# Two expert layers: sixteen tiles of token sums moved from behind the loop over blocks into its turns

## The diff under test

A table made on VectorE before the loop (`sums`) gives for each block a tile that is due, and the group that it lies in; it counts groups of the first 16 tiles (`EARLY`) as open some blocks (`LAG`, 6 and 3) after the block that completes them. Each loop turn then adds up one tile; where none is due it is a blank tile 25. What of the 16 is left is added up in a loop behind (`catch_up`), and tiles 16 to 24 as before. GpSimd waits for its gathers of the first four groups to land before it goes on, to count them. Output chunks are of eight tiles instead of six, and the first two wait for `catch_up`.

```diff
+EARLY = 4 * GN
+LAG = (6, 3)
...
+    def sums(self, dve, layer):
...
+        link(dve.memset(self.unit[:], 1.0))
+        link(dve.memset(self.done[:, 0:1], 0.0))
+        link(dve.tensor_copy(self.from_[:], k["NEED"][:, 0:groups]))
+        link(dve.tensor_scalar(self.from_[:], self.from_[:], 2.0, float(1 + LAG[layer]), ALU.mult, ALU.add))
+        link(dve.tensor_tensor(self.open[:], count.unsqueeze(1).to_broadcast(shape),
+                               self.from_[:].unsqueeze(2).to_broadcast(shape), ALU.is_ge))
+        link(dve.tensor_reduce(self.most[:], self.open[:].rearrange("o g j -> o j g"), AX.X, ALU.add))
+        link(dve.tensor_scalar(self.most[:], self.most[:], float(GN), None, ALU.mult))
+        link(dve.tensor_tensor_scan(self.done[:, 1:NB + 1], self.unit[:], self.most[:], 0.0, ALU.add, ALU.min))
...
+        link(dve.tensor_scalar(k["DUE"][:], self.tile[:], float(NT), None, ALU.add))
+        link(dve.tensor_scalar(k["DUEGROUP"][:], self.wait[:], 1.0, None, ALU.add))
...
-                for lo in range(0, whole, 6):
-                    hi = min(lo + 6, whole)
-                    sp.wait_ge(x_ready, hi)
+                for lo in range(0, whole, 8):
+                    hi = min(lo + 8, whole)
+                    if hi <= EARLY:
+                        sp.wait_ge(caught, 1)
+                    else:
+                        sp.wait_ge(x_ready, hi - EARLY)
...
+                if g < EARLY // GN:
+                    if not layer:
+                        pool.wait_ge(residual, 1)
+                    for n in range(GN * g, GN * g + GN):
+                        pool.wait_ge(back_in[n], 16 * TOPK * (layer + 1))
+                    pool.sem_inc(gathered, 1)
...
+            def weighted(out, n, j, rows):
+                return dve.scalar_tensor_tensor(out=out, in0=back[:, at(n), j, :], scalar=k["W12"][:, at(n), j],
+                                                in1=rows, op0=ALU.mult, op1=ALU.add)
+
             def step(j, b, i, first, last):
                 half[0] = i + b
+                looped = not isinstance(j, int)
+                if looped:
+                    n, = table_values(nc, mybir.EngineType.DVE, k["DUE"], j, [NT])
+                    group = dve.value_load(k["DUEGROUP"][0:1, at(j)], min_val=1, max_val=EARLY // GN + 1)
+                    dve.wait_ge(gathered, group)
+                    dve.sem_inc(tally, 1)
+                    dve.wait_ge(early_x, j - 1)
+                    dve.sem_inc(tally, 1)
+                    weighted(part[b][:].unsqueeze(1), n, 0, base[:, at(n), :]).then_inc(part_done, 1)
                 copy_turned(j + 1, 1 - b)
+                if looped:
+                    dve.wait_ge(part_done, j - 2)
+                    dve.sem_inc(tally, 1)
+                    weighted(X[:, at(n), :], n, 1, part[b][:].unsqueeze(1)).then_inc(early_x, 1)
                 dve.wait_ge(y_done, j + 1)
                 dve.wait_ge(rest_in[b], 16 * (i + 1))
                 wait_if(dve, y_out[b], 16 * i if not first else 0)
                 for r in range(BR):
                     ins = dve.tensor_tensor(y[b][:, r, :], pY[b][r][:, 0:D], rest[b][:, B2 - G:], ALU.add)
                 ins.then_inc(y_ready, 1)
+                if looped and not layer:
+                    dve.wait_ge(early_x, j)
+                    dve.sem_inc(tally, 1)
+                    dve.bn_stats(ST[:, at(n), :], X[:, at(n), :])
+
+            def catch_up(blocks):
...
+                lo = dve.value_load(k["CATCH"][0:1, 0:1], min_val=0, max_val=NT)
+                hi = dve.value_load(k["CATCH"][0:1, 1:2], min_val=EARLY, max_val=NT + 1)
+                dve.wait_ge(gathered, EARLY // GN + 1)
+                dve.wait_ge(early_x, 2 * blocks)
+                dve.sem_inc(tally, 1)
+                with dve.Fori(0, hi - lo) as c:
...
+                dve.sem_inc(caught, 1)
...
             copy_turned(0, 0)
-            over_blocks(dve, step)
+            order.sums(dve, layer)
+            dve.memset(back[:, NT, :, :], 0.0).then_inc(blank, 1)
+            dve.memset(k["W12"][:, NT, :], 0.0).then_inc(blank, 1)
+            dve.wait_ge(blank, 2)
+            dve.sem_inc(gathered, 1)
+            dve.sem_inc(early_x, 2)
+            blocks = over_blocks(dve, step)
+            catch_up(blocks)
```

More of the change, by code:

```diff
@@ L1686, in _ @@
             link(dve.reciprocal(wsum[:], wsum[:]))
-            link(dve.tensor_tensor(k["W12"][:, :, 0], m1[:], wsum[:], ALU.mult))
-            link(dve.tensor_tensor(k["W12"][:, :, 1], m2[:], wsum[:], ALU.mult))
+            link(dve.tensor_tensor(k["W12"][:, 0:NT, 0], m1[:], wsum[:], ALU.mult))
+            link(dve.tensor_tensor(k["W12"][:, 0:NT, 1], m2[:], wsum[:], ALU.mult))
             for hit in (hit1, hit2):
@@ L1775, in __init__ @@
         self.need, self.need_i = sb("need", [1, NGRP]), sb("need_i", [1, NGRP], I32)
-        self.step, self.diag_ready, self.keys_ready, self.hit_ready, self.rows_done, self.ready = (
+        self.from_, self.open = sb("open_from", [1, EARLY // GN]), sb("open", [1, EARLY // GN, NB])
+        self.most, self.unit, self.done = sb("open_tiles", [1, NB]), sb("unit", [1, NB]), sb("done", [1, NB + 1])
+        self.due, self.tile, self.wait = sb("due", [1, NB]), sb("due_tile", [1, NB]), sb("due_group", [1, NB])
+        self.wait_i, self.steps, self.last = sb("due_group_i", [1, NB], I32), sb("steps", [1, 1]), sb("last", [1, 1])
+        self.all = sb("all_done", [1, 1])
+        self.step, self.diag_ready, self.keys_ready, self.hit_ready, self.rows_done, self.ready, self.sum_step = (
             stack.enter_context(nc.semaphore(tag + what)) for what in
-            ("step", "diag_ready", "keys_ready", "hit_ready", "rows_done", "ready"))
+            ("step", "diag_ready", "keys_ready", "hit_ready", "rows_done", "ready", "sum_step"))
     def vector(self, dve):
@@ L1832, in vector @@
         dve.tensor_scalar(k["NEED"][:], self.need_i[:], 1, None, ALU.arith_shift_right).then_inc(self.ready, 1)
+    def sums(self, dve, layer):
+        k, C = self.k, self.k["C"]
+        link = Chain(dve, self.sum_step)
+        groups = EARLY // GN
+        shape = [1, groups, NB]
+        count = C[0:1, C_COUNT:C_COUNT + NB]
+        link(dve.memset(self.unit[:], 1.0))
[7 more added lines that the diff above has]
+        link(dve.tensor_tensor_scan(self.done[:, 1:NB + 1], self.unit[:], self.most[:], 0.0, ALU.add, ALU.min))
+        before, after = self.done[:, 0:NB], self.done[:, 1:NB + 1]
+        link(dve.tensor_tensor(self.due[:], after, before, ALU.subtract))
+        link(dve.tensor_copy(self.wait_i[:], before))
+        link(dve.tensor_scalar(self.wait_i[:], self.wait_i[:], GN.bit_length() - 1, None, ALU.arith_shift_right))
+        link(dve.tensor_copy(self.wait[:], self.wait_i[:]))
+        link(dve.tensor_scalar(self.wait[:], self.wait[:], 1.0, None, ALU.add))
+        link(dve.tensor_tensor(self.wait[:], self.wait[:], self.due[:], ALU.mult))
+        link(dve.scalar_tensor_tensor(out=self.tile[:], in0=before, scalar=-float(NT), in1=self.due[:], op0=ALU.add,
+                                      op1=ALU.mult))
+        link(dve.tensor_scalar(k["DUE"][:], self.tile[:], float(NT), None, ALU.add))
+        link(dve.tensor_scalar(k["DUEGROUP"][:], self.wait[:], 1.0, None, ALU.add))
+        link(dve.tensor_copy(self.steps[:], k["EPAIRS"][:]))
+        link(dve.tensor_scalar(self.steps[:], self.steps[:], 2.0, None, ALU.mult))
+        link(dve.scalar_tensor_tensor(out=self.due[:], in0=count, scalar=self.steps[:, 0:1], in1=after, op0=ALU.is_le,
+                                      op1=ALU.mult))
+        link(dve.tensor_reduce(self.last[:], self.due[:], AX.X, ALU.max))
+        link(dve.tensor_scalar(self.all[:], self.last[:], float(EARLY), None, ALU.is_ge))
+        link(dve.scalar_tensor_tensor(out=k["CATCH"][:, 0:1], in0=self.all[:], scalar=float(NT - EARLY), in1=self.last[:],
+                                      op0=ALU.mult, op1=ALU.add))
+        link(dve.tensor_scalar(k["CATCH"][:, 1:2], self.all[:], float(NT + 1 - EARLY), float(EARLY), ALU.mult, ALU.add))
@@ L1880, in experts @@
         pack_in = k["PACK_IN"] = [sem(f"pack_in{b}") for b in range(2)]
-        normed = sb("normed", [P, NT, D]) if layer else k["R"][:, 0:NT, :]
+        normed = sb("normed", [P, NT, D]) if layer else k["R"]
+        base = X if layer else k["R"]
         every = None if layer else sb("every", [P, NEXP, G])
@@ L1889, in experts @@
         rest = [sb(f"rest{b}", [P, SIZE - G]) for b in range(2)]
-        back = sb("back", [P, NT, TOPK, D])
+        back = sb("back", [P, NT + 1, TOPK, D])
+        part = [sb(f"part{b}", [P, D]) for b in range(2)]
+        gathered, part_done, early_x, caught = sem("gathered"), sem("part_done"), sem("early_x"), sem("caught")
+        blank, caught_part = sem("blank"), sem("caught_part")
         sums, warm = [sb(f"sum{b}", [P, D]) for b in range(RING)], sb("warm", [P, 1])
@@ L1995, in _ @@
                 whole = N // P
```

(36 more changed lines are left out.)

## What the kernel has to compute

```python
# first expert layer, tokens = layernorm(x); x = x + out
rw, re = jax.lax.top_k(probs, TOP_K)
rw = rw / jnp.maximum(rw.sum(-1, keepdims=True), 1e-12)
out = tokens
for e in range(E):
    h = jax.nn.gelu(tokens @ w1[e] + b1[e], approximate=False)    # 256 hidden
    y = h @ w2[e] + b2[e]
    out = out + combine[:, e:e + 1] * y
...
# second expert layer, xe = layernorm(layernorm(x)) * ln_g + ln_b; x = x + out
h = jax.nn.gelu(jnp.einsum('end,edh->enh', xe, W1) + b1[:, None, :], approximate=False)  # 1024 hidden
y = jnp.einsum('enh,ehd->end', h, W2) + b2[:, None, :]
out = (weights[:, :, None] * sel).sum(axis=1)     # sel: y of the token's two experts
```

## The kernel as it stood

| | |
|---|---|
| median of 3 runs | 2950.78 us (2949.67 to 2956.08) |
| profiled execution, its own time | 2945.86 us |
| its span in the trace | 2944.0 us |
| PE (TensorE) busy | 2146.8 us, 73% |
| DVE (VectorE) busy | 1453.0 us, 49% |
| ACT (ScalarE) busy | 1259.9 us, 43% |
| POOL (GpSimd) busy | 767.9 us, 26% |
| first expert layer, from the first normalised tile to its last statistics | 1631.7 to 1905.8 us |
| second expert layer, its end | 2944.0 us |

### Profiler output for the unedited kernel

One profiled execution on the slowest core, in us unless ns is written; L12 is line 12 of the kernel. 1 busy time (PEld: TensorE's weight loads), 2 busy tenths in 40 slices (PEclk: granted clock), 3 DMA queues, 4 the chain that ended last, 5 costly groups with the idle time before them and its releaser, 6 DMA issues. The chain is left out here.

```text
span 2944.0 us, 50350 instructions
## 1 busy us (share of the span) xinstructions
PE 2146.8 (73%) x10909; PEld 1707.9 (58%) x10910; DVE 1453.0 (49%) x3074; ACT 1259.9 (43%) x2553; POOL 767.9 (26%) x771
## 2 busy tenths in 40 slices
PE   2788884666767767677997067398879843999995
PEld 1344452445555555555886056288878842888884
DVE  7799873556666656667344322545522451111113
ACT  1799923455555555552223023144554630222221
POOL 0000013455555555532000633252022015002013
PEclk9999996888988888999996588699989956999997
DMA  5422223555555555531000345243233204555554
GB/s 209 174 75 75 75 86 109 141 143 141 145 148 149 145 145 138 145 99 38 1 0 0 142 128 150 83 121 95 84 108 105 87 16 167 199 194 202 197 199 143
DMA packets 184057, 353.62 MB, mean 120 GB/s; under 512 B 55474, under 2 KB 138871, under 8 KB 179255
## 3 DMA queue, kind: packets, MB, share of 16 engines
q1 hardware_dynamic: 130584, 199.44, 20.5%
q0 software_dynamic: 45520, 145.80, 17.4%
q10 hardware_dynamic: 7888, 7.60, 0.8%
HBM read 275.27 MB, written 77.47 MB: 120 GB/s over the span
## 5 line engine op out<-in xcount | busy, mean ns | idle before, releaser
L864 POOL DMA_INDIRECT kv_pair<-kv,gather_idx x448 | 432.2, 965 | 400.6 <-DVE R_kept L874 243.4
L966 PE MATMUL p_edge_q<-QX_kept,onehot_turned 128*128 x904 | 302.1, 464 | 258.2 <-ACT onehot_turned L929 174.3
L966 PEld LDWEIGHTS p_edge_q<-QX_kept,onehot_turned 128*128 128x128 f32 x904 | 183.0, 220 | 358.7 <-issue 330.7
L2118 ACT ACTIVATE experts_hidden<-experts_p_hidden,experts_pack 128x256 f32<-128x256 f32 x290 | 134.6, 473 | 468.0 <-PE experts_p_hidden L2159 351.0
L2538 PE MATMUL gnn_p<-gnn_y_high,gnn_counts_wide 128*128 128x256 f32 (+1 forms) x1250 | 313.6, 291 | 4.5 <-ACT gnn_counts_wide L2294 2.8
L2159 PE MATMUL experts_p_hidden<-experts_turned,experts_pack 128*128 128x256 f32 x1160 | 277.0, 395 | 42.3 <-issue 22.6
L2538 PE MATMUL gnn_p<-gnn_y_low,gnn_counts_wide 128*128 128x256 f32 (+1 forms) x1250 | 307.6, 286 | 0.0
L2168 PE MATMUL experts_p_y<-experts_pack,experts_hidden 128*128 128x256 f32 x1160 | 268.5, 387 | 20.7 <-issue 16.8
L2159 PEld LDWEIGHTS experts_p_hidden<-experts_turned,experts_pack 128*128 128x128 f32 x1160 | 229.0, 198 | 80.6 <-issue 30.2
L974 PE MATMUL p_sums<-R_kept 128*128 128x265 f32 x896 | 269.3, 428 | 0.0
L2168 PEld LDWEIGHTS experts_p_y<-experts_pack,experts_hidden 128*128 128x128 f32 x1160 | 219.0, 193 | 53.1 <-issue 18.9
(11 more groups left out here) (421 smaller groups left out, 3487.2 us busy)
## 6 DMA issues: line engine op xcount, KB each, us to landing
experts_pack<-experts SPq DMA_DIRECT2D x29, 2052.0 KB
gnn_counts<-adj SPq DMA_DIRECT2D x400, 104.0 KB, 2.2
adj<-adj_counts SPq DMA_DIRECT2D x100, 208.0 KB, 1.9
experts_rows<-slots_in SPq DMA_DIRECT2D x60, 256.0 KB
experts_rest<-experts SPq DMA_DIRECT2D x59, 130.0 KB
slots_out<-experts_y ACTq DMA_DIRECT2D x29, 256.0 KB
slots_out<-experts_y SPq DMA_DIRECT2D x29, 256.0 KB
kv_pair<-kv,gather_idx POOLq DMA_INDIRECT x448
```

The costliest lines, as they stand in the source:

```text
L864: pool.indirect_dma_start(kv[r][:, j, :], None, a["kv"], bass.IndirectOffsetOnAxis(ap=idx[r][:, j:j + 1], axis=0)).then_inc(kv_in[r], 16)
L966: mm = pe.matmul(pQ[q][:, j, 0:QW], oht[q][:, j, :], QX[:, at(w), :].squeeze(1), start=True, stop=True)
L2118: act.activation(hid[b][:, h, :], pH[h % NH][:, 0:BT], ACT.Gelu, bias=pack[b][:, B1 + h:B1 + h + 1]).then_inc(gelu_done, 1)
```

## Expected

It took ScalarE with TensorE to set the first layer's 4.03 us block, with VectorE at or slightly over it after the change. Sum: 2950.8 + 6 + 1 - 1 + 0 = 2957 us, 2947 to 2973 in 8 of 10 cases.

## On the chip

The edit hardly moved the run time (+0.37%).

| | before | after |
|---|---|---|
| median | 2950.17 us (42 runs, 2934.39 to 2962.45) | 2960.89 us (42 runs, 2948.36 to 2971.29) |
| ratio | | 1.0037, 95% interval 1.0027 to 1.0046 |
| profiled execution, span | 2944.0 us | 2959.2 us |
| DVE (VectorE) busy | 1453.0 us | 1488.6 us |
| POOL (GpSimd) busy | 767.9 us | 762.3 us |

The change costs 10.7 us. In what follows a stage is the difference of two start times in a trace; the tail of a layer is the stretch from its last y addition (bias into y, VectorE) to its last weighted sum, and a gap is GpSimd's idle time ahead of the first gather of a group of four tiles.

A forecast was written before the change was run, and what follows sets the result against it.

The forecast's parts named there:

- its largest term: First expert layer's loop: VectorE stands slightly over the 4.03 us block, about 6 us more over 26 blocks.
- the term set at zero: Second layer: 14 us blocks hide the added work; output stores and GpSimd's wait move the end about 1 us either way.
- The first layer's loop: First expert layer: 1.38 us of sums and statistics plus 1 to 1.8 us overhead overfill VectorE's 2.6 us; about 6 us.
- the 0.3 us over the pace in each of 26 blocks: First layer's loop: VectorE 0.3 us too much a block, less what longer stalls absorb, about 6 us in all.
- The table: Before the first block: a chain of some 22 VectorE steps, 4 to 5 us, of which 1 us shows in the first layer.
- The sums are off the path: Both layers' ends: the last sum waits for its gather (6.52 and 3.16 us), so taking 16 earlier sums away moves neither.
- GpSimd beside a quieter VectorE: GpSimd's gathers, running beside a quieter VectorE, save 1 us.
- The second layer neutral: Second layer: 14 us blocks hide added work; output stores and GpSimd's wait move the end about 1 us either way; 0.

## Review

### Why the time came out as forecast, and the terms did not

The forecast was 2957 us, 6.8 us slower than before; measured were 2960.9 us, 10.7 us slower (ratio 1.0037, 1.0027 to 1.0046). The direction was right and the time is in the range, but that the sum comes near is luck: its largest term is nearly nothing, and the term set at zero is the largest. Single gaps of two executions of one kernel differ by over 1 us, so the stages below carry the argument only where several traces agree.

**The main cause.** Neither layer's end waited for the sums that the change moves off; it waited for GpSimd's gathers. So nothing came back for what the change adds, and the larger part of what it adds hangs on the fourth group of tiles. GpSimd waits for that group to land before it counts on; in the second layer its four tiles are not yet due when the loop ends and are added up in a loop behind, and the output of the first tiles waits for that. With only three groups made early the kernel took 1.0014 times the time of before (0.9999 to 1.0029) in place of 1.0037; the two intervals overlap by 0.0002, and the ratios may be of two chips. From the fourth group's first gather to the end of the second layer it took 55.9 us in place of 61.4, as before the change (55.7).

Within that stretch the trace places most of the 5.8 us in the gap ahead of the fifth group, which went from 6.1 to 11.8 us. There GpSimd counts the stored blocks from the first on, in 13 turns. Before, the count began beside the gathers of the fourth group, and nine turns were left for the gap; with a wait for these gathers to land, all 13 come behind it. In three kernels that have this wait and turns of 0.45 to 0.48 us the gap is 9.5 to 9.7 us, in the five traces without it 5.95 to 6.2, so the wait costs about 3.5 us in its place. The turns of 0.64 us, which only the changed kernel has there, add 2.2 us. Not all of it reaches the end: the next gap was 1.2 us shorter, 6.3 us in place of 7.6.

Which part of the fourth group's handling costs in the whole time is open, since two other runs do not fit with the wait alone. The old kernel with this one wait lost nothing measurable (1.0004, 0.9987 to 1.0021), because its next gap was 2.8 us shorter. The changed kernel without the wait, with the sums behind the loop and the late output kept, was back at 56.9 us in that stretch but no faster in all (1.0048, 1.0025 to 1.0072). The sums behind the loop and the late output are therefore not ruled out as a cost.

**The first layer's loop, forecast at 6 us: about half a microsecond.** The idle time of VectorE was read rightly, 2.6 us a block. The forecast priced the table reads, waits and addresses at 1 to 1.8 us, which no row gave, and took it that they would run over. They cost 1.33 and about 0.83 us in alternate blocks, 1.08 us in the mean, with 1.38 us of new work: together 2.46 us, just inside the idle time. A block took 4.06 us, before 4.03. The step that failed is the 0.3 us over the pace in each of 26 blocks: measured were 0.02 to 0.03 us.

**The table, forecast at 1 us: 1 to 2 us.** The chain took VectorE 5.2 us, forecast were 4 to 5. The traces with the table have 153.6 to 155.7 us from the first copy to the last y addition of the first layer, those without it 152.0 to 153.9, so the step is right within what single traces can tell. In the second layer it is hidden: VectorE waits another 26.8 us for the second block's turned rows behind it.

**The sums are off the path: right, by a thinner margin than it looked.** The last tile's sum waits 6.5 us for its gather in the first layer before the change and 7.7 us after. But when GpSimd's count of stored blocks was made to go on from group to group, in the kernel before, VectorE's last wait shrank to 1.6 us. With that edit in both kernels, the change turned from a loss into 0.9990 (0.9973 to 1.0006) against 1.0016 (1.0001 to 1.0032). It is not shown that the moved sums did this: the two traces differ by 1.6 us in the first layer's tail, but by 8.7 us in the second layer's loop, where the changed kernel's landing wait keeps the gathers of the first two groups 7.0 us apart and the other kernel issues them 0.3 us apart.

**GpSimd beside a quieter VectorE, forecast at -1 us.** Right in its place: eight gathers of the first layer's fifth group took 9.7 to 10.0 us in the four traces with the change there, and 10.2 to 10.6 us in the five without it. It is lost again in the gaps ahead of the next two groups, which were 4.7 and 5.0 us before and 6.3 us each after. The first layer's tail took 40.9 to 41.4 us in all four traces that have the change there, and 37.5 to 40.1 in the five that don't (kernels with the count left as it was): 1 to 4 us. The gaps are GpSimd's counting from the first block, in turns of 0.45 to 0.48 us before and after; what grew is how many of the 14 turns are left when the gathers end, nine and ten after the change, seven and seven before it (ten and four in a second trace of that kernel). Why fewer of them run beside the gathers was not tested. The landing waits are not the reason, since the old kernel with them alone had gaps of 3.6 and 3.5 us.

**The second layer neutral: wrong.** This was the step that failed most. The change made in the second layer alone cost 1.0032 (1.0006 to 1.0057), in the first alone 1.0029 (1.0011 to 1.0047). The forecast saw GpSimd's wait for its own gathers and gave it 1 us either way, without following what stands behind it: the count of all blocks before the next group may start, part of which had run beside the gathers. The gap ahead of the fifth group went from 6.1 to 11.8 us.

**What stays open.** The old kernel with GpSimd's landing waits for the first four groups in both layers, and nothing else of the change, was faster than before, 0.9949 (0.9920 to 0.9978), though the waits were expected to cost. Its trace, of its slowest execution, shows a second layer's loop 7 to 8.5 us shorter than in the two traces of the kernel before, with shorter blocks beside the gathers; so waits that keep groups of gathers apart may help the blocks beside them, which no run tested by itself. The old kernel with the continued count gained 8 us in the first layer's tail by its trace and was no faster (1.0016); the trace shows the gain spent in the second layer's loop, 424.0 us in place of 413.4. Between executions of one kernel, 25 us and more lie, so stages and totals agree only in the mean.

### What to carry to other kernels

Ahead of moving work off the end of a stage, look at what the last piece of that work waits for: if it is a transfer that another engine issues, follow that engine's own instructions back, its waits and its counting included. A wait that is added on that engine also holds up what stands in program order behind it and had run beside the transfers; here that were four of 13 turns of a count, and it showed first as a longer gap ahead of the next group. Where one engine ends a stage 6.5 us behind another, work taken off the other does not shorten it; when the late engine was made quicker, that first layer's tail fell from 39.7 to 31.4 us, and only from there on does the other engine's work begin to matter. And see whether what one stage gains is spent in another: the same edit lengthened the second layer's loop by over 10 us.

### What the runs showed of the hardware

The same counting loop of two waits and an increment runs at different speeds in one program. It stands once for each group in the program, and the length of its turn goes with the copy: in both traces of the kernel before it is 0.48 us ahead of the fifth group of the second layer and 0.64 us ahead of the sixth, and 0.48 and 0.45 us ahead of the sixth and seventh of the first layer. The chain of waits shows it for the second layer:

```profile
2900.11 0.11 issue
...
2900.58 0.11 issue
```

```profile
2915.69 0.17 issue
...
2916.33 0.17 issue
```

In the changed kernel it is the other way round, 0.64 us ahead of the fifth group (the rows of 0.18 us further up) and 0.48 us ahead of the sixth:

```profile
2931.05 0.11 issue
...
2931.53 0.11 issue
```

The piece shown is the time from the end of the loop's branch to the first instruction of the next turn, 0.11 us in the short turns and 0.17 to 0.18 us in the long ones. The instructions themselves have the same durations in both: 50 ns for the first, 32 ns for the last before the branch, 45 ns for the branch in the median. So a long turn differs by the time between instructions. The Trainium skill, in "Advanced Engine Details and Errata" under "Control Flow Timing", gives a compare-and-branch as about 108 ns; the trace's records of it are 45 ns long, and from its start to the next turn's first instruction it is 0.16 us in the short turns and 0.22 us in the long ones. Why one copy of the loop takes longer than another is not shown.

Beside each of the first four groups of gathers, in every kernel, one block of the first layer takes 9 to 12 us in place of 4, and VectorE's idle time ahead of its copy is put down to "remote" (8.2 us before the change). The Trainium skill, in "Runtime: NRT & Kernel Launch" under "Instruction fetch mechanics", says that a taken branch whose target lies outside the fetched window waits for a transfer. That would fit a fetch queued behind the gathers' traffic; no run here tested it.
